# The last two experts' rows returned by one-hot products of rounded and low halves, with the table of pairs kept for six experts

## The chip, the cores and the metric

The kernel runs on one core of one Trainium2 chip. The metric is the time of one execution on the device in microseconds; the median of three runs is given for the kernel before.

## The reference, cut to what matters

One decoder layer on 8 sequences (b) of 128 tokens of width 128: causal self-attention with 16 heads, cross-attention to a context of 77 rows, and a mixture of 8 experts with two choices per token and a capacity of 160 rows per expert and choice. Each part is added to its input. The part that matters here is the last:

```python
for k in range(TOP_K):                      # 2 choices
    eid = top_k_idx[:, k]; ew = top_k_probs[:, k]
    ...
    valid = pos < capacity
    disp = zeros((E, capacity, D)).at[eid, pos_c].add(where(valid[:, None], x_flat, 0.0))
    gate = silu(einsum('ecd,efd->ecf', disp, wi_gate))
    up = einsum('ecd,efd->ecf', disp, wi_up)
    expert_out = einsum('ecf,edf->ecd', gate * up, wo)
    out = out + where(valid[:, None], ew[:, None] * expert_out[eid, pos_c], 0.0)
return x + out
```

So each token gets back two rows, one from each of its experts, each times its weight.

## The kernel before

The program is written by hand for five engines: each has its own list of instructions in program order, and they meet at semaphores.

**Ahead of the experts.** Attention runs in 32 steps of four heads. Behind it, batch by batch, come the cross-attention, the router and the choice of slots; GpSimd scatters each token's row (128 values, its weight, and the number of its destination) into a table in HBM, `dispatched_rows`, ordered by expert, 324 slots each. SyncE loads each expert's slots back into `dsp` or `dsp_filled` (`held(e)` in the code): three tiles (`NT`) of 108 partitions (`TILE`), each row with its weight in column `D` and its destination in column `D + 1`.

**The expert loop.** It has 8 x 4 steps; step i works on expert e = i // 4 and quarter f = i % 4 of its 512 hidden units (`FC` = 4). Products are made from halves: every operand is split into a high half, rounded to fp32r, and a low half, the remainder, and `split_mm` (L1086 to L1088) makes low x high, high x high and high x low. In step i TensorE makes the gate and up products (128x324 outputs) once the product of step i - 2 is done (`h_ok`), then the down product of step i - 3. ScalarE makes the silu (L749) and the high half of the hidden values (L758); VectorE makes gate times up (`hT`, L1059) and its low half (L1034). Between them stand each expert's steps at places given by `AT`: transposing the next rows in (L1328), their high and low halves (L714, L1028), turning the output back to rows (L723, L1370), and weighing them into `eo` on ScalarE (L738, `weigh`). The last expert's down product is made by rows in plain float32 from the unsplit weights (`down_last`, L1357).

The weights of experts 5 to 7 are split inside this loop: ScalarE makes their high halves at the steps in `HI_AT` (`late_hi`) and VectorE the low ones at those in `LO_AT` (`late_lo`, L987). The weights of the first five lie in `w_first`, high and low.

**The way back.** For experts 0 to 6 GpSimd scatters the weighed rows of `eo` into a second table in HBM, `pairs` (L585), three scatters per expert, one row per token and choice. When all have landed, the table is loaded into `y_sb` by four DMAs, two issued by SyncE (L446) and two by ScalarE (L766). The last expert's rows go another way: VectorE compares `token`, the number of every token, with the row's token (`one_hot`, L1047), six times 108x512, at steps 21 to 26; TensorE multiplies these one-hots with the rows of `eo` (L1404) in plain float32, 8 batches x 3 tiles. VectorE adds the sums of two batches at a time to `x2` (L1073), then the two halves of the table (L1078, L1079), and SyncE stores each pair of batches (L450).

Of the kernel before, what the change touches and what calls it, by code (L numbers as in the profile page):

```python
# [5 lines left out]
F32 = mybir.dt.float32  # L6
# [9 lines left out]
def decoder_layer(nc, x, ctxT, q_w, k_w, v_w, w_w, wk, wv, bv, wq, bq, woT, bo, gate_wT,  # L16
# [16 lines left out]
    WR = 5  # L33
# [35 lines left out]
    with ExitStack() as ctx:  # L69
# [127 lines left out]
        to_token = sb("to_token", [P, NT, B, T])  # L197
        dest = sb("dest", [P, NT], I32)
        dest_f = sb("dest_f", [P, NT])
# [24 lines left out]
        zeroed oh_slot_ok slotf_ok token_ok to_token_ok back_ps back_ok sum_ok stored""".split()  # L224
# [46 lines left out]
        HI_AT = {at: 3 * WR + 3 + i for i, at in enumerate((3, 5, 7, 14, 17))}  # L271
        LO_AT = {at: 3 * WR + i for i, at in enumerate((2, 4, 6, 8, 10, 12, 16, 19))}
# [93 lines left out]

        def held(e):

            return dsp_filled[:, e, :, :] if e < FILLED else dsp[:, e - FILLED, :, :]
# [7 lines left out]
        def _(sp):  # L377
# [76 lines left out]
        def _(pool):  # L454
# [126 lines left out]
            for e in range(LAST):  # L581
                for i in range(NT):
# [6 lines left out]
                        bounds_check=2 * N - 1, oob_is_err=False).then_inc(added[e % 2], 16)  # L589

        @block.scalar
        def _(act):
# [132 lines left out]
            def weigh(e):  # L725
# [3 lines left out]
                if e >= 2:  # L729
                    act.wait_ge(added[e % 2], 16 * NT * (e // 2))  # L730
                if e < FILLED:
                    act.wait_ge(rows_in[e], 32)
                for i in range(NT):
# [4 lines left out]
                    a.activation(eo[0:TILE, e % 2, i, :], src,  # L738
# [24 lines left out]
            for i in range(2):  # L763
                act.wait_ge(added[i], 16 * NT * ((LAST + 1 - i) // 2))
            for i in range(1, B // 2, 2):
                act.dma_start(y_sb[:, 2 * i:2 * i + 2, :, :], pairs_of[:, 2 * i:2 * i + 2, :, :]) \  # L766
                    .then_inc(y_in[i], 16)

        @block.vector
        def _(dve):  # L770
# [266 lines left out]
            def one_hot(i, b):  # L1037

                if b == 0:
                    if i == 0:  # L1040
                        dve.wait_ge(rows_in[LAST], 16)
                        dve.wait_ge(S["token_ok"], 1)
                        link(v.tensor_scalar(dest[0:TILE, :], held(LAST)[0:TILE, :, D + 1].bitcast(I32), 1, None,
                                             ALU.logical_shift_right))
                        link(v.tensor_copy(dest_f[0:TILE, :], dest[0:TILE, :]))
                half = slice(b, b + B // 2)
                v.tensor_scalar(to_token[0:TILE, i, half, :], token[0:TILE, half, :], dest_f[0:TILE, i:i + 1],  # L1047
                                None, ALU.is_equal).then_inc(S["to_token_ok"], 1)

            dispatch_lo(0)  # L1050
            for i in range(E * FC + 1):
# [13 lines left out]
                if ONE_HOT_AT <= i < ONE_HOT_AT + 2 * NT:  # L1065
                    one_hot((i - ONE_HOT_AT) // 2, (i - ONE_HOT_AT) % 2 * (B // 2))
                if i in LO_AT:
                    late_lo(LO_AT[i])

            for i in range(B // 2):  # L1070
                dve.wait_ge(S["back_ps"], i + 1)
                two = x2[:, 2 * i:2 * i + 2, :].rearrange("p b d -> p (b d)")
                v.tensor_tensor(two, two, ps[:, BACK[i], 0:2 * D], ALU.add).then_inc(S["back_ok"], 1)  # L1073
            for i in range(B // 2):
                dve.wait_ge(y_in[i], 16)
                dve.wait_ge(S["back_ok"], i + 1)
                two = x2[:, 2 * i:2 * i + 2, :]
# [373 lines left out]
```

## Time and profile before

| what | value |
|---|---|
| median of three runs | 219.88 us (219.81 to 221.48) |
| the profiled execution: its own time | 221.56 us |
| its span | 219.6 us |
| TensorE products busy | 197.0 us, 90% of the span |
| VectorE busy | 157.6 us, 72% |
| ScalarE busy | 147.3 us, 67% |
| GpSimd busy | 126.0 us, 57% |

A profile comes from one execution on the chip. Its span runs from the first to the last instruction, and the execution's own time has a little more around it. Engines are PE (TensorE), PEld (its weight loads), DVE (VectorE), ACT (ScalarE), POOL (GpSimd) and SP (SyncE); a q behind the name is the engine's queue of DMA issues. A row of the timeline has its start and duration in us; in brackets stands how long the engine was idle ahead of it and what ended that. Operations of an engine overlap by part of their latency, so the distance from start to start is often less than a duration. A float32 product shows as two records in the trace.

### The profile page before, as it was taken

To read this page: it belongs to the slowest core of one execution; us is meant where nothing else is said; L and a number is where in the kernel's file an instruction comes from. 1 tells how busy PE (TensorE), PEld (TensorE's weight loads), DVE (VectorE), ACT (ScalarE), POOL (GpSimd) and SP (SyncE) were. 2 spreads that over 40 slices of the span, in tenths; PEclk is the share of its full clock that TensorE was granted. 3 is DMA by queue.
4 is the path that set the end of the run, shared out by engine and by line. 5 is a ranking of instruction groups with operands and counts; after the bars stand their busy time and mean duration, and the time that the engine had idled before them with its cause. 6 is when DMAs were issued, how large, how long until landed. Compare 5 with 4: busy or idle time off the path is not lost.

```text
span 219.6 us, 5200 instructions
## 1 busy us (share of the span) xinstructions
PE 197.0 (90%) x1581; PEld 169.9 (77%) x1581; DVE 157.6 (72%) x657; ACT 147.3 (67%) x501; POOL 126.0 (57%) x181
## 2 busy tenths in 40 slices
PE   5889798999999989999999888869899999999870
PEld 5876677887887868888877667647599999999870
DVE  1816858647879977978798798576388888896035
ACT  3449855659969859969787596645188778776300
POOL 3473313457797886977858769753811455565500
PEclk9999999999999999999999999995899999999997
DMA  5999900003031004000130041020143400100045
GB/s 162 301 345 245 255 12 3 0 3 110 36 108 40 24 3 145 27 0 17 44 113 27 0 135 38 12 74 0 41 122 99 152 25 22 31 20 20 21 132 163
DMA packets 18182, 17.16 MB, mean 78 GB/s; under 512 B 2909, under 2 KB 13728, under 8 KB 18156
## 3 DMA queue, kind: packets, MB, share of 16 engines
q1 hardware_dynamic: 15276, 13.81, 20.8%
q0 software_dynamic: 1520, 1.98, 3.1%
q10 hardware_dynamic: 1360, 1.05, 1.6%
q8 instruction: 13, 0.21, 0.4%
q14 instruction: 13, 0.11, 0.1%
HBM read 11.94 MB, written 5.15 MB: 78 GB/s over the span
## 4 chain that ended last, share of the span: by engine, by line
PE 45%; POOL 15%; DVE 15%; issue 13%; ACT 5%; DMA 4%; POOLq 1%; SPq 0%; DVEq 0%; ACTq 0%
PE ps L1086 9%; PE ps L1088 8%; PE ps L1087 8%; POOL p_sb L567 5%; PE ps L1169 5%; POOL dispatched_rows L558 4%; POOL w_lo L514 2%; DVE rows L929 2%; DVE sbase L946 2%; PE ps L1263 2%; ACT p_sb L644 2%; DMA y_sb<-pairs 2%; PE ps L1178 2%; DMA qkw_sb<-k_w 2%; PE ps L1153 2%
## 5 line engine op out<-in xcount | busy, mean ns | idle before, releaser
L644 ACT ACTIVATE p_sb<-s_sb,smin 128x128 f32<-128x128 f32 x128 | 49.9, 397 | 4.1 <-DVE smin L837 3.9
L567 POOL TENSOR_TENSOR p_sb<-p_sb,sinv 128x512 f32<-128x512 f32 x32 | 34.0, 1063 | 27.8 <-DVE sinv L846 27.6
L837 DVE CUSTOM_DVE_ANT_0 s_sb<-ps,causal 128x128 f32<-128x128 f32 x128 | 29.4, 284 | 12.5 <-PE ps L1169 12.5
L623 ACT COPY qk_sb<-ps 128x512 f32<-128x512 f32 x32 | 18.7, 584 | 22.1 <-PE ps L1088 21.7
L644 ACT ACTIVATION_READ_ACCUMULATOR p_sb<-s_sb,smin 128x1 f32 x128 | 24.8, 194 | 0.0
L585 POOL DMA_INDIRECT pairs<-eo,dsp x15 | 15.7, 1043 | 13.7 <-ACT eo L738 10.7
L1086 PE MATMUL ps<-xnT_lo,qkw_hi 128*128 128x256 f32 x64 | 21.1, 330 | 1.3 <-issue 0.9
L1195 PE MATMUL ps<-pT_sb,v_sb 128*64 128x128 f32 x256 | 21.0, 285 | 0.1
L1178 PE MATMUL ps<-ident,p_sb 128*128 128x128 f32 x128 | 19.5, 274 | 0.9 <-POOL p_sb L567 0.9
L514 POOL TENSOR_TENSOR w_lo<-w_raw,w_hi 128x512 fp32r<-128x512 f32 x15 | 19.6, 1306 | 0.0
L558 POOL DMA_INDIRECT dispatched_rows<-rows,slot x16 | 17.0, 1062 | 4.4 <-POOL rows L554 2.7
L1169 PE MATMUL ps<-qk_sb 64*128 64x128 f32 x256 | 18.6, 285 | 0.7 <-ACT qk_sb L623 0.7
L1087 PE MATMUL ps<-xnT_hi,qkw_hi 128*128 128x256 f32 x64 | 18.4, 288 | 0.0
L1088 PE MATMUL ps<-xnT_hi,qkw_lo 128*128 128x256 f32 x64 | 18.3, 287 | 0.0
L1169 PEld LDWEIGHTS ps<-qk_sb 64*128 64x128 f32 x256 | 15.5, 187 | 3.5 <-ACT qk_sb L623 1.2
L749 ACT ACTIVATE sg<-ps 128x324 f32<-128x324 f32 x32 | 14.3, 447 | 5.3 <-PE ps L1088 4.5
L1195 PEld LDWEIGHTS ps<-pT_sb,v_sb 128*64 128x64 f32 x256 | 13.3, 136 | 5.1 <-issue 3.2
L1178 PEld LDWEIGHTS ps<-ident,p_sb 128*128 128x128 f32 x128 | 14.9, 141 | 2.6 <-POOL p_sb L567 1.3
L1263 PE MATMUL ps<-ww_sb,yT_sb 128*128 128x128 f32 x128 | 15.9, 276 | 0.7 <-DVE oh L940 0.7
L1034 DVE TENSOR_TENSOR hT_lo<-hT,hT_hi 128x324 fp32r<-128x324 f32 x28 | 13.8, 493 | 3.7 <-ACT hT_hi L758 3.6
L1059 DVE TENSOR_TENSOR hT<-ps,sg 128x324 f32<-128x324 f32 x28 | 13.7, 490 | 3.2 <-ACT sg L749 2.0
L1263 PEld LDWEIGHTS ps<-ww_sb,yT_sb 128*128 128x128 f32 x128 | 15.0, 192 | 1.1 <-ACT yT_sb L630 1.1
(191 smaller groups left out, 558.5 us busy)
## 6 DMA issues: line engine op xcount, KB each, us to landing
w_raw<-wgT SPq DMA_DIRECT2D x8, 256.0 KB, 2.9
w_raw<-wuT SPq DMA_DIRECT2D x8, 256.0 KB, 3.2
w_raw<-wdT SPq DMA_DIRECT2D x8, 256.0 KB, 3.7
dispatched_rows<-blank SPq DMA_DIRECT2D x3, 438.8 KB
pairs<-blank SPq DMA_DIRECT2D x1, 1024.0 KB, 9.1
dsp<-dispatched_rows SPq DMA_DIRECT2D x6, 164.5 KB
x_sb<-x SPq DMA_DIRECT2D x4, 128.0 KB, 4.8
vw_sb<-v_w SPq DMA_DIRECT2D x1, 512.0 KB, 6.5
```

Source lines behind the costliest of these rows:

```text
L514: g.tensor_tensor(split_w(1, e, k), w_raw[:, e % 2, k, :], split_w(0, e, k).bitcast(F32), ALU.subtract).then_inc(S["w_lo_ok"], 1)
L558: pool.indirect_dma_start(out=disp, out_offset=bass.IndirectOffsetOnAxis(ap=slot[:, b, c:c + 1], axis=0), in_=rows[:, b % 2, c, :], in_off ...
L567: g.tensor_tensor(p_sb[:, n % 4, :, :], p_sb[:, n % 4, :, :], sinv[:, n % 4, :].unsqueeze(2).to_broadcast([P, GH, T]), ALU.mult) \
L644: last = a.activation(p_sb[:, n % 4, h, :], s_sb[:, n % 2, h, :], ACT.Exp, bias=smin[:, n % 4, h:h + 1], scale=-1.0, accum_out=ssum[:, n % ...
L837: last = v.tensor_tensor_reduce(out=s_sb[:, n % 2, h, :], in0=ps[:, SC[n % 3], h * T:(h + 1) * T], in1=causal[:, :], scale=S_SCALE, scalar ...
L1086: mm(out_ap, w_hi_ap, m_lo_ap, start=start, stop=False)
L1087: mm(out_ap, w_hi_ap, m_hi_ap, start=False, stop=False)
L1088: return mm(out_ap, w_lo_ap, m_hi_ap, start=False, stop=stop)
L1169: last = mm(ps[:, SC[(2 * m + r) % 3], i * T:(i + 1) * T], unit[rows_r, 0, :], unit[rows_r, 1, :], start=True, stop=True)
L1178: last = nc.tensor.transpose(ps[:, PT, j * T:(j + 1) * T], p_sb[:, n % 4, j, :], ident[:, :])
L1195: last = mm(ps[r:r + DV, YB, col:col + T], v_sb[:, b % 2, GH * g + j, :], pT_sb[:, n % 2, j, :], start=True, stop=True)
L1263: last = mm(ps[:, m, 0:D], yT_sb[:, b % 2, p, :], ww_sb[:, p, :], start=(p == 0), stop=(p == NP - 1))
```

## The change

- Experts 6 and 7 (`BY_PE`) both go back by one-hot products; the table `pairs` is written by experts 0 to 5 alone (`IN_TABLE` = 6), so GpSimd issues 18 scatters where it issued 21.
- A one-hot is written as fp32r, and the weighed rows of experts 6 and 7 as a high half (rounded by ScalarE as it weighs them) beside a low half, 256 columns in all, in memory that held split weights of experts 0 and 1 (`halves_of`, `one_hot_of`). The low halves are made by six operations on VectorE behind the loop (L1093). TensorE then makes 2 x 8 x 3 products of 256 columns; the two halves are summed by VectorE.
- There are twelve one-hot operations on VectorE, six per expert, at steps 5 to 25, with a wait for the last expert's rows ahead of the first. The late high and low halves of the weights stand at other steps.
- All four loads of the table are issued by SyncE. GpSimd adds the table's two halves (L610), and VectorE makes three additions per pair of batches: the high halves' sums, the low halves' sums, the table.

```diff
+        BY_PE = [E - 2, E - 1]
+        IN_TABLE = E - len(BY_PE)
-        ONE_HOT_AT, BACK = 5 * FC + 1, GATE + UP
+        ONE_HOT_AT = {i: j for j, i in enumerate((5, 7, 8, 10, 11, 13, 16, 17, 19, 21, 24, 25))}
...
-        HI_AT = {at: 3 * WR + 3 + i for i, at in enumerate((3, 5, 7, 14, 17))}
-        LO_AT = {at: 3 * WR + i for i, at in enumerate((2, 4, 6, 8, 10, 12, 16, 19))}
+        HI_AT = {at: 3 * WR + 3 + i for i, at in enumerate((7, 10, 13, 16, 20))}
+        LO_AT = {at: 3 * WR + i for i, at in enumerate((2, 4, 6, 9, 12, 15, 18, 22))}
...
+        def halves_of(e, j):
+            return w_first[1][0:TILE, BY_PE.index(e), j, 0:2 * D]
+        def one_hot_of(e, j, half):
+            if e == LAST:
+                return to_token[0:TILE, j, half * B // 2:(half + 1) * B // 2, :]
+            return w_first[0][0:TILE, half, j, :].rearrange("p (b t) -> p b t", t=T)
...
-                sp.wait_ge(added[i], 16 * NT * ((LAST + 1 - i) // 2))
-            for i in range(0, B // 2, 2):
+                sp.wait_ge(added[i], 16 * NT * ((IN_TABLE + 1 - i) // 2))
+            for i in range(B // 2):
                 sp.dma_start(y_sb[:, 2 * i:2 * i + 2, :, :], pairs_of[:, 2 * i:2 * i + 2, :, :]) \
...
-            for e in range(LAST):
+            for e in range(IN_TABLE):
...
+            for i in range(B // 2):
+                pool.wait_ge(y_in[i], 16)
+                one, other = (y_sb[:, 2 * i:2 * i + 2, k, :] for k in range(2))
+                g.tensor_tensor(one, one, other, ALU.add).then_inc(S["table_ok"], 1)
...
+            def one_hot(i):
+                which, rest = divmod(i, 2 * NT)
+                e, (j, half) = BY_PE[1 - which], divmod(rest, 2)
+                if rest == 0:
+                    dve.wait_ge(rows_in[e], 16)
+                    dve.wait_ge(S["token_ok"], 1)
+                    if e != LAST:
+                        dve.wait_ge(S["oT_ps"], 2)
+                    link(v.tensor_scalar(dest[0:TILE, which, :], held(e)[0:TILE, :, D + 1].bitcast(I32), 1, None,
+                                         ALU.logical_shift_right))
+                    link(v.tensor_copy(dest_f[0:TILE, which, :], dest[0:TILE, which, :]))
+                v.tensor_scalar(one_hot_of(e, j, half), token[0:TILE, half * B // 2:(half + 1) * B // 2, :],
+                                dest_f[0:TILE, which, j:j + 1], None, ALU.is_equal).then_inc(S["to_token_ok"], 1)
...
+            for e in BY_PE:
+                for i in range(NT):
+                    dve.wait_ge(S["eo_ok"], NT * e + (i + 1 if e == LAST else NT))
+                    src = ps[0:TILE, LAST_B[i], 0:D] if e == LAST else ps[0:TILE, OUT_B, i * D:(i + 1) * D]
+                    v.scalar_tensor_tensor(out=halves_of(e, i)[:, D:2 * D], in0=src,
+                                           scalar=held(e)[0:TILE, i, D:D + 1],
+                                           in1=halves_of(e, i)[:, 0:D].bitcast(F32), op0=ALU.mult,
+                                           op1=ALU.subtract).then_inc(S["eo_lo_ok"], 1)
...
+                link(v.tensor_tensor(two, two, back[:, :, 0, :], ALU.add))
+                link(v.tensor_tensor(two, two, back[:, :, 1, :], ALU.add))
+                dve.wait_ge(S["table_ok"], i + 1)
+                v.tensor_tensor(two, two, y_sb[:, 2 * i:2 * i + 2, 0, :], ALU.add).then_inc(S["sum_ok"], 1)
...
+            for which, e in enumerate(BY_PE):
+                pe.wait_ge(S["eo_lo_ok"], NT * (which + 1))
+                pe.wait_ge(S["to_token_ok"], 4 * NT)
+                for i in range(B // 2):
+                    for b in (2 * i, 2 * i + 1):
+                        for j in range(NT):
+                            half, at = divmod(b, B // 2)
+                            last = mm(ps[:, BACK[i], b % 2 * 2 * D:(b % 2 + 1) * 2 * D],
+                                      one_hot_of(e, j, half)[:, at, :], halves_of(e, j),
```

VectorE, expert loop, steps 5 to 7, before (`hT` is gate times up, `hT_lo` its low half, `w_later` the late weights' low half):

```order
L1059 TENSOR_TENSOR hT<-ps,sg 128x324
L1034 TENSOR_TENSOR hT_lo<-hT,hT_hi 128x324
L1059 TENSOR_TENSOR hT<-ps,sg 128x324
L1034 TENSOR_TENSOR hT_lo<-hT,hT_hi 128x324
L987 TENSOR_TENSOR w_later<-w_raw,w_later 128x512
L1059 TENSOR_TENSOR hT<-ps,sg 128x324
L1034 TENSOR_TENSOR hT_lo<-hT,hT_hi 128x324
```

VectorE, the same three steps after:

```order
L1077 TENSOR_TENSOR hT<-ps,sg 128x324
L1050 TENSOR_TENSOR hT_lo<-hT,hT_hi 128x324
L1062 TENSOR_SCALAR dest<-dsp 108x3
L1064 CAST dest_f<-dest 108x3
L1065 TENSOR_SCALAR to_token<-token,dest_f 108x512
L1077 TENSOR_TENSOR hT<-ps,sg 128x324
L1050 TENSOR_TENSOR hT_lo<-hT,hT_hi 128x324
L1003 TENSOR_TENSOR w_later<-w_raw,w_later 128x512
L1077 TENSOR_TENSOR hT<-ps,sg 128x324
L1050 TENSOR_TENSOR hT_lo<-hT,hT_hi 128x324
L1065 TENSOR_SCALAR to_token<-token,dest_f 108x512
```

A one-hot with its two small operations now stands in step 5 and a second one-hot in step 7; ahead of the products of steps 6 and 8 nothing of this kind stood before.

VectorE, the end of its list before (`h_last` are the last expert's hidden values, `x` is `x2`):

```order
L1059 TENSOR_TENSOR h_last<-ps,sg 128x324 x3
L1073 TENSOR_TENSOR x<-x,ps 128x256 x4
L1078 TENSOR_TENSOR x<-x,y_sb 128x256
L1079 TENSOR_TENSOR x<-x,y_sb 128x256
L1078 TENSOR_TENSOR x<-x,y_sb 128x256
L1079 TENSOR_TENSOR x<-x,y_sb 128x256
```

VectorE, the end of its list after (`w_lo` is the memory of `halves_of`):

```order
L1077 TENSOR_TENSOR h_last<-ps,sg 128x324 x3
L1093 SCALAR_TENSOR_TENSOR w_lo<-ps,dsp,w_lo 108x128 x6
L1101 TENSOR_TENSOR x<-x,ps 128x256
L1102 TENSOR_TENSOR x<-x,ps 128x256
L1104 TENSOR_TENSOR x<-x,y_sb 128x256
L1101 TENSOR_TENSOR x<-x,ps 128x256
L1102 TENSOR_TENSOR x<-x,ps 128x256
L1104 TENSOR_TENSOR x<-x,y_sb 128x256
```

The four additions from PSUM stood together ahead of the table's eight; now each pair of batches has two from PSUM and one from the table, and six low halves stand ahead of them all.

TensorE, the end of its list before (`w_later` are split weights, `w_raw` unsplit ones):

```order
L1086 MATMUL ps<-dT_lo,w_later 128x324
L1087 MATMUL ps<-dT_hi,w_later 128x324
L1088 MATMUL ps<-dT_hi,w_later 128x324
L1370 MATMUL ps<-ident,oT 108x128 x3
L1357 MATMUL ps<-w_raw,h_last 108x128 x12
L1404 MATMUL ps<-eo,to_token 128x128 x24
```

TensorE, the end of its list after (`w_hi` is the memory of expert 6's one-hots):

```order
L1111 MATMUL ps<-dT_lo,w_later 128x324
L1112 MATMUL ps<-dT_hi,w_later 128x324
L1113 MATMUL ps<-dT_hi,w_later 128x324
L1395 MATMUL ps<-ident,oT 108x128 x3
L1382 MATMUL ps<-w_raw,h_last 108x128 x12
L1431 MATMUL ps<-w_lo,w_hi 128x256 x24
L1431 MATMUL ps<-w_lo,to_token 128x256 x24
```

The 24 products of 128 columns at the end are now 48 of 256, expert 6's first.

## Rows read from the trace of the kernel before

**Rows 1.** Busy time by stretch; last columns: TensorE clock, DMA share, GB/s.
```profile
191.00:197.00 6.00, 6.00 (x44) 5.98 (x44) 5.62 (x15) 4.75 (x14) 2.99 (x4) 1.00 0.10 27
...
166.50:167.00 0.50, 0.50 (x5) 0.50 (x5) 0.37 (x2) 0.34 (x2) 0.00 (x0) 1.00 0.10 34
```

**Rows 2.** The chain that ended last, its end: start us, us, what.
```profile
207.67 2.69 DMA pairs<-eo,dsp
210.38 3.73 DMA y_sb<-pairs
214.13 0.44 DVE x L1078
...
216.98 0.42 DVE x L1079
```

**Rows 3.** Timeline of the tail: start us, us, engine, line, operation.
```profile
202.00 0.99 POOL L585 DMA_INDIRECT pairs<-eo,dsp  x1 [0.30 <-issue]
...
203.67 2.78 PE L1357 MATMUL ps<-w_raw,h_last 128*108 128x128 f32 x24
...
206.12 0.88 ACT L738 ACTIVATE eo<-ps,dsp 108x128 f32<-108x128 f32 x3 [1.36 <-PE ps L1357]
...
207.10 5.60 PE L1404 MATMUL ps<-eo,to_token 108*128 108x128 f32 x48 [0.64 <-issue]
...
208.71 0.42 DVE L1073 TENSOR_TENSOR x<-x,ps 128x256 f32<-128x256 f32 x1 [4.60 <-PE ps L1404]
...
214.59 0.43 DVE L1079 TENSOR_TENSOR x<-x,y_sb 128x256 f32<-128x256 f32 x1
```

**Rows 4.** Landing times of y_sb's loads; SyncE's queue, the loads of the rows.
```profile
DMA to landing us min/median/max: 3.7/4.3/4.9
...
161.50 2.10 SPq L432 DMA_DIRECT2D dsp<-dispatched_rows  x5
```

**Rows 5.** Timeline of TensorE in the attention part, products of 128x256, first and last of eleven.
```profile
15.53 0.28 PE L1087 MATMUL ps<-xnT_hi,qkw_hi 128*128 128x256 f32 x1
...
16.70 0.28 PE L1088 MATMUL ps<-xnT_hi,qkw_lo 128*128 128x256 f32 x1
```

**Rows 6.** Timeline of VectorE in the expert loop.
```profile
166.79 0.49 DVE L1059 TENSOR_TENSOR hT<-ps,sg 128x324 f32<-128x324 f32 x1
...
171.51 0.68 DVE L987 TENSOR_TENSOR w_later<-w_raw,w_later 128x512 fp32r<-128x512 f32 x1
172.11 0.48 DVE L1059 TENSOR_TENSOR hT<-ps,sg 128x324 f32<-128x324 f32 x1
...
190.56 0.16 DVE L1043 TENSOR_SCALAR dest<-dsp 108x3 int32<-108x3 int32 x1
...
191.07 0.49 DVE L1047 TENSOR_SCALAR to_token<-token,dest_f 108x512 f32<-108x512 f32 x1
191.47 0.49 DVE L1059 TENSOR_TENSOR hT<-ps,sg 128x324 f32<-128x324 f32 x1
```

**Rows 7.** Timeline of TensorE in the expert loop.
```profile
168.13 0.31 PE L1086 MATMUL ps<-dT_lo,w_hi 128*128 128x324 f32 x1
...
172.28 0.31 PE L1088 MATMUL ps<-hT_hi,w_lo 128*128 128x324 f32 x1
172.65 0.42 PE L1086 MATMUL ps<-dT_lo,w_hi 128*128 128x324 f32 x1
```

**Rows 8.** Groups by line: a page row, then duration ns min/median/max of single lines.
```profile
L567 POOL TENSOR_TENSOR p_sb<-p_sb,sinv 128x512 f32<-128x512 f32 x32 | 34.0, 1063 | 27.8 <-DVE sinv L846 27.6
...
L1047 DVE TENSOR_SCALAR to_token<-token,dest_f x6: 476/478/486, 191.1 to 198.2; 108x512 f32<-108x512 f32 x6
...
L981 DVE CAST w_hi<-w_raw x15: 392/415/1078, 32.4 to 118.1; 128x512 fp32r<-128x512 f32 x15
...
L946 DVE SCALAR_TENSOR_TENSOR sbase<-idxf,base_row x8: 148/1108/1224, 60.1 to 151.9; 128x2 f32<-128x2 f32 x8
...
L919 DVE SCALAR_TENSOR_TENSOR x<-ps,s2inv,x x8: 339/350/352, 54.0 to 148.8; 128x128 f32<-128x128 f32 x8
```

More of the change, by code:

```diff
@@ L196, in decoder_layer @@
         token = sb("token", [P, B, T])
-        to_token = sb("to_token", [P, NT, B, T])
-        dest = sb("dest", [P, NT], I32)
-        dest_f = sb("dest_f", [P, NT])
+        to_token = sb("to_token", [P, NT, B, T], F32R)
+        dest = sb("dest", [P, 2, NT], I32)
+        dest_f = sb("dest_f", [P, 2, NT])
         h_last = sb("h_last", [P, FC, SLOTS])
@@ L737, in weigh @@
                         src = ps[0:TILE, LAST_B[i], 0:D]
-                    a.activation(eo[0:TILE, e % 2, i, :], src,
+                    a.activation(eo[0:TILE, e % 2, i, :] if e < IN_TABLE else halves_of(e, i)[:, 0:D], src,
                                  ACT.Copy, scale=held(e)[0:TILE, i, D:D + 1]).then_inc(S["eo_ok"], 1)
@@ L761, in _ @@
                     late_hi(HI_AT[i])
[L763 to L767, printed above, removed]
         @block.vector
@@ L1064, in _ @@
                 expert_steps(2 * i + 1, (("lo", dispatch_lo),))
-                if ONE_HOT_AT <= i < ONE_HOT_AT + 2 * NT:
-                    one_hot((i - ONE_HOT_AT) // 2, (i - ONE_HOT_AT) % 2 * (B // 2))
+                if i in ONE_HOT_AT:
+                    one_hot(ONE_HOT_AT[i])
                 if i in LO_AT:
                     late_lo(LO_AT[i])
+            for e in BY_PE:
[6 more added lines that the diff above has]
+                                           op1=ALU.subtract).then_inc(S["eo_lo_ok"], 1)
             for i in range(B // 2):
+                two = x2[:, 2 * i:2 * i + 2, :]
+                back = ps[:, BACK[i], :].rearrange("p (b h d) -> p b h d", b=2, h=2)
                 dve.wait_ge(S["back_ps"], i + 1)
[L1072 to L1077, printed above, removed]
-                link(v.tensor_tensor(two, two, y_sb[:, 2 * i:2 * i + 2, 0, :], ALU.add))
-                v.tensor_tensor(two, two, y_sb[:, 2 * i:2 * i + 2, 1, :], ALU.add).then_inc(S["sum_ok"], 1)
+                link(v.tensor_tensor(two, two, back[:, :, 0, :], ALU.add))
+                link(v.tensor_tensor(two, two, back[:, :, 1, :], ALU.add))
+                dve.wait_ge(S["table_ok"], i + 1)
+                v.tensor_tensor(two, two, y_sb[:, 2 * i:2 * i + 2, 0, :], ALU.add).then_inc(S["sum_ok"], 1)
         @block.tensor
@@ L1398, in _ @@
             pe.wait_ge(S["h_ok"], E * FC)
-            pe.wait_ge(S["eo_ok"], NT * E)
-            pe.wait_ge(S["to_token_ok"], 2 * NT)
-            for i in range(B // 2):
-                for b in (2 * i, 2 * i + 1):
-                    for j in range(NT):
-                        last = mm(ps[:, BACK[i], b % 2 * D:(b % 2 + 1) * D], to_token[0:TILE, j, b, :],
-                                  eo[0:TILE, LAST % 2, j, :], start=(j == 0), stop=(j == NT - 1))
-                last.then_inc(S["back_ps"], 1)
+            for which, e in enumerate(BY_PE):
[7 more added lines that the diff above has]
+                                      one_hot_of(e, j, half)[:, at, :], halves_of(e, j),
+                                      start=(which == 0 and b % 2 == 0 and j == 0),
+                                      stop=(which == 1 and b % 2 == 1 and j == NT - 1))
+                    if e == LAST:
+                        last.then_inc(S["back_ps"], 1)
 def kernel(**inputs):
```

16 lines of the change are left out of this document (3 added, 13 removed).

## The prediction

> **What bounds the kernel now.** I read three views. First the table of stages, to see which engine is full where: in the expert loop (191 to 197 us) TensorE is busy all 6.00 us and VectorE 5.62 us [rows 1]. So there are two regimes: a loop that TensorE bounds, with VectorE close behind, and a tail that is a chain of latencies. Then the chain of waits, read from its end [rows 2]: expert 6's last scatter into the table leaves GpSimd at 207.67 and lands 2.69 us later; then the table is read back, 3.73 us; then eight additions run from 214.13, the last starting at 216.98 and lasting 0.42, so all adding ends at 217.40. The last store and the end of the program take the 2.2 us to 219.6; no computing engine but VectorE stands in these rows. Third, the timeline of the tail [rows 3], to see what is idle beside that chain: TensorE's one-hot pass of expert 7 (48 records, 5.60 us) starts at 207.10 and its sums are in at 212.7, before the table is there. The table of the last-but-one expert's rows sets the end, and TensorE has room beside it.
>
> **The change, part by part.** The profiled execution took 221.56 us for a span of 219.6 (1.96 us lie around it); the median of the three runs is 219.88. I work out a difference in the profiled execution and take it off the median.
>
> *The table path.* Only experts 0 to 5 go into the table. Expert 5's last scatter is issued at 202.00 [rows 3]; with the 2.69 us of the last one [rows 2] it lands at 204.7. The four loads, now all on SyncE, are issued from there. In the trace of before the four landed between 3.7 and 4.9 us after their issue [rows 4]. Its issues of this kind take SyncE 2.10 us for five [rows 4], so the fourth leaves 1.3 us behind the first. That puts the first at 208.4 and the last at 209.7 to 210.9. GpSimd, which has nothing else left, adds the two halves of each pair: 128x256 is not in the trace; half of the 128x512 product's 1.06 us [rows 8] is 0.53, and the whole 1.06 is the upper bound. With 0.53 the first sum is there at 208.9 and the last by 211.4, with 1.06 at 209.5 and by 212.7. They are needed at 211.1, 212.4, 213.6 and 214.9 (below). So 5.7 us of the old chain come off the path, and what is late next is TensorE and VectorE.
>
> *The one-hot passes.* Before: 24 float32 products of 128 columns, 48 records in 5.60 us, 0.113 from start to start. Now: 2 experts x 8 batches x 3 tiles = 48 products of 256 columns in fp32r. In the attention part such products of 128x256 stand in a row of eleven from 15.53 to 16.70 [rows 5]: 1.17 / 10 = 0.117 us from start to start. So 48 x 0.117 = 5.6 us: twice the rows for the same time. They start earlier: TensorE's last products of expert 7 end at 206.45 (203.67 + 2.78), where the old pass waited for expert 7's weighed rows until 207.10. The new pass begins with expert 6, whose rows ScalarE weighs ahead of expert 7's (206.12), behind the transposes that TensorE makes ahead of its last products (203.67), and whose three low halves cost VectorE about 0.35 us each (the nearest shape, L919 [rows 8]): all while TensorE is busy. I take 206.4. Expert 7's high halves come at 206.12 + 0.88 = 207.0, its low halves by 207.5, and TensorE wants them only at 206.4 + 24 x 0.117 = 209.2: hidden, with 1.7 us to spare. The first pair of batches is complete after 30 products: 206.4 + 3.51 = 209.91. Before, VectorE started 0.25 us after the last record of the pair (207.10 + 12 x 0.113 = 208.46, first add at 208.71 [rows 3]). So VectorE starts at 210.16. The other pairs follow every 6 x 0.117 = 0.70 us, faster than VectorE takes them.
>
> *The final additions.* Each pair now has three additions of 128x256 in a row (high, low, table). A dependent one starts 0.46 us after the one before it (214.13 to 214.59), an independent one 0.35 us after (214.59 to 214.94) [rows 2, 3]. So 0.46 + 0.46 + 0.35 = 1.27 us per pair, and the last ends at 210.16 + 3 x 1.27 + 0.92 + 0.42 = 215.31, against 217.40. **Gain 2.09 us.** The four additions of expert 7's sums, once hidden under the table's latency, are now on the path; that is why not all 5.7 us come back. The bounds: if TensorE starts only at 207.1, as before, the gain is 1.4; if the additions from PSUM were as quick as independent ones (0.35), it would be up to 2.9. The stores keep their 2.2 us.
>
> *The loop.* VectorE gets twelve one-hots in place of six, and the order changes. The first stands in step 5 and has two small operations ahead of it; with them it took 0.91 us (190.56 to 191.47), by itself 0.40 from start to start (191.07 to 191.47) [rows 6], for a duration of 0.48 [rows 8]. The usual operation of 324 columns lasts 0.48 to 0.49 as well, so 0.40 too; a late low half takes 0.60 (171.51 to 172.11) [rows 6]. Writing it rounded is not in the trace; the copy L981 writes 512 rounded columns in 0.39 to 0.42 [rows 8], while two-source operations of 512 last 0.68 (171.51). I take 0.40; the bounds are 0.40 and 0.60. An expert's four steps cost VectorE eight products and remainders and one dispatch remainder, 3.6 us; with two late low halves and two one-hots (steps 4 to 7, the small operations included) 6.1, with one and three (8 to 11) 5.4, with two and one (12 to 15) 5.2, with one and three and the small ones (16 to 19) 5.9, later 4.6 or less. TensorE's expert has 42 records (36 products, 6 transposes), and 44 are at work in the 6.00 us of rows 1: just under 6 us. So VectorE is nearly full for 16 steps. What counts is its lag: TensorE's step i needs the product of step i-2. Followed through: if VectorE had no time to spare ahead of the product of step 6 (166.79), the 0.91 move its end to 166.79 + 0.91 + 0.49 = 168.19 [rows 6]; TensorE wants it at 168.13, where its step 8 starts [rows 7]: late by 0.1 at most. ScalarE's own wait then absorbs most of the delay. The one stall that the loop has now comes with a late low half in step 8: TensorE goes from 172.28 to 172.65 instead of 0.15 us later, because the product of step 9 starts at 172.11 and ends at 172.59 [rows 6, 7]. The change puts a one-hot (0.40) where that low half (0.60) stood, so the stall of 0.22 should all but go. Against that stand two or three places with under 0.1 us of slack. I take 0.1 us gained, with bounds of 0.3 gained and 1.0 lost. The low halves are still in time: expert 5's are done in step 6, expert 6's in step 15 and expert 7's in step 22, ahead of steps 20, 24 and 28.
>
> *The rows of expert 7.* The first one-hot waits for its rows. They are the last of five loads issued from 161.50 over 2.10 us [rows 4]; the DMA share is down to 0.10 in 166.5 to 167 [rows 1], so they have landed about 166.5. VectorE comes to them at 166.6. Cost 0 to 0.2; I take 0.
>
> *A lock.* The operation L946, of two columns, takes 0.148 us at least but 1.108 at the median [rows 8]: VectorE's operations with both operands in SBUF are held while GpSimd computes. L919, whose operand comes from PSUM, stays at 0.34 to 0.35. The third addition of each pair is of the first kind, and GpSimd's four new additions end near the first of them (211.1): a hold of 0 to 0.5 us, of which I take 0 since they should be over by then. The Trainium skill has this as a rule (SBUF — State Buffer, section "SBUF: two separate sides"): VectorE with two SBUF inputs and a reading GpSimd operation exclude each other for a whole instruction. The trace agrees for L946. By that rule a meeting at 211.1 would add up to 0.5 us (217.7 becomes 218.2).
>
> The Trainium skill (TensorE: Matmul & The Clock Gate, section "Wait — 56ns, not 53.3ns?") gives N columns at 2.4 GHz plus 2.5 ns from start to start, so an estimated 0.109 us for 256 columns. The rows show 0.117, so the measured one stands; by the rule VectorE would start 30 x 0.008 = 0.24 us sooner.
>
> **Sum:** -2.09 (tail) - 0.1 (loop) = -2.19: 219.4 in the profiled execution, **217.7** against the median of 219.88.
>
> **The rivals.**
> *VectorE falls behind in the loop.* For it: 6.1 us of work against 6.0 in steps 4 to 7, and a load that lands at about the moment when it is asked for. If the rows come 0.5 us late, or one-hots cost 0.60 (12 x 0.2 = 2.4 us more, of which the fuller steps pass on about half), TensorE loses 0.5 to 1.5: 218.2 to 219.2. Against: lag up to 1.3 us is covered, and ScalarE sets the pace there.
> *The one-hots are held by GpSimd's scatters*, which ends slower. Place: steps 5 to 25, where ten of the twelve one-hots meet scatters of 1.0 to 1.3 us. If each is held like L946, 0.6 us or more, steps 4 to 23 cost VectorE 27 + 6 = 33 us against TensorE's 30: 3 us lost or more, less 2.1 gained: 220.8, up to 223. It decides from 0.6 us per one-hot. Against: the six one-hots of before lasted 0.476 to 0.486 with scatters beside them [rows 8].
> *The table is last again.* If the four loads on one queue landed one after another, 3.7 us each, the last would come at 219.5 and the end 3 us later than before: 223. Against: the four of before ran beside each other, and the slowest still landed 4.9 us after its issue [rows 4]; one behind another they would have needed far more.
> *The rounded products are no quicker*: at float32's 0.227 us per 128 columns the passes would take 22 us. Rows 5 speak against it.
>
> **How the numbers follow.** Forecast (with 217.1 to 218.2 as its own range): 0.76. VectorE behind in the loop: 0.15. Scatters hold the one-hots: 0.05. Table last, or products no quicker: 0.04 together. The range of 217.0 to 219.1 leaves the last two out, and a little below. A change of under 1% (2.2 us) is about what a measurement of this kernel can't tell from none: 217.68 lies in the middle of the forecast's own range, so faster by over 1% gets somewhat over half of 0.76, 0.45; within 1% 0.48; slower 0.07.
>
> **What would show it.** Right: the passes of 48 products start by 206.5 and take 5.7 us; VectorE's first final addition near 210.2, pairs 1.27 us apart, none waiting for GpSimd or DMA; table loads issued near 204.7; one-hots at 0.48; TensorE's loop no longer than before. Wrong: TensorE waiting for VectorE around 168 or 178; one-hots of 0.6 us or more; VectorE's first one-hot waiting for the DMA; table additions that hold the third addition.

## The result, and the profile after

The changed kernel takes 219.49 us at the median of 20 runs (217.58 to 221.30); over the same number of runs the kernel before takes 220.95 us (219.63 to 222.89). The ratio is 0.9926 with a 95% interval from 0.9896 to 0.9955: faster, by 0.7%. The medians, here and below, are of all runs, while the ratios leave out the slow ones, over 1.5% above the fastest of their kernel. Forecast were 217.7 us and a range of 217.0 to 219.1; the measured time lies outside it. Set against 220.95 in place of the 219.88 of three runs, the forecast difference of 2.19 us would have meant 218.76, still 0.7 us too low.

The profiled executions show where the time went, if each is cut at the same two instructions: "the loop" runs from the start of VectorE's dispatch remainder of expert 1 to the start of expert 7's first row product on TensorE, "the tail" from there to the end of the last addition.

| stretch | before | after | difference |
|---|---|---|---|
| up to the loop | 159.66 | 157.77 | -1.89 |
| the loop | 44.01 | 45.40 | +1.39 |
| the tail | 13.73 | 11.73 | -2.00 |
| last stores | 2.2 | 2.2 | 0.0 |
| span | 219.6 | 217.1 | -2.5 |

**The tail** came out as worked out. The timeline after, to be read against [rows 3]:

```profile
203.17 2.78 PE L1382 MATMUL ps<-w_raw,h_last 128*108 128x128 f32 x24
...
203.82 1.75 SPq L463 DMA_DIRECT2D y_sb<-pairs  x4
...
205.71 3.12 PE L1431 MATMUL ps<-w_lo,w_hi 108*128 108x256 f32 x24
205.96 0.87 DVE L1093 SCALAR_TENSOR_TENSOR w_lo<-ps,dsp,w_lo 108x128 fp32r<-108x128 f32 x3 [0.80 <-ACT w_lo L759]
207.51 2.12 POOL L610 TENSOR_TENSOR y_sb<-y_sb 128x256 f32<-128x256 f32 x3 [5.04 <-DMA y_sb<-pairs]
...
208.67 2.99 PE L1431 MATMUL ps<-w_lo,to_token 108*128 108x256 f32 x24
209.58 0.42 DVE L1101 TENSOR_TENSOR x<-x,ps 128x256 f32<-128x256 f32 x1 [2.75 <-PE ps L1431]
210.03 0.42 DVE L1102 TENSOR_TENSOR x<-x,ps 128x256 f32<-128x256 f32 x1
210.15 0.73 POOL L610 TENSOR_TENSOR y_sb<-y_sb 128x256 f32<-128x256 f32 x1 [0.52 <-DMA y_sb<-pairs]
210.49 0.68 DVE L1104 TENSOR_TENSOR x<-x,y_sb 128x256 f32<-128x256 f32 x1
211.09 0.41 DVE L1101 TENSOR_TENSOR x<-x,ps 128x256 f32<-128x256 f32 x1
...
214.48 0.42 DVE L1104 TENSOR_TENSOR x<-x,y_sb 128x256 f32<-128x256 f32 x1
```

The reader is to see four things. The pass begins 2.54 us after expert 7's row products (forecast 2.73), and both experts take from 205.71 to 211.66. VectorE's first addition comes 6.41 us after those products (forecast 6.49). GpSimd's additions take 0.73 us each (forecast 0.53, at most 1.06), the last from 210.15 to 210.88. And the first third addition, at 210.49, lasts 0.68 us where its fellows last 0.42: it ends 0.29 us after GpSimd's. This is the hold that the forecast priced at 0 to 0.5 us and took as 0.

**The loop** lost 1.39 us, where 0.1 was to be gained. The timeline around step 7:

```profile
164.27 0.48 DVE L1050 TENSOR_TENSOR hT_lo<-hT,hT_hi 128x324 fp32r<-128x324 f32 x1
...
165.88 0.17 DVE L1062 TENSOR_SCALAR dest<-dsp 108x3 int32<-108x3 int32 x1 [1.12 <-DMA dsp<-dispatched_rows]
...
166.09 0.31 PE L1113 MATMUL ps<-hT_hi,w_lo 128*128 128x324 f32 x1
...
166.69 0.48 DVE L1077 TENSOR_TENSOR hT<-ps,sg 128x324 f32<-128x324 f32 x1
...
167.32 0.39 PE L1111 MATMUL ps<-dT_lo,w_hi 128*128 128x324 f32 x1 [0.92 <-DVE hT L1077]
```

VectorE is done at 164.75, waits 1.12 us for the last expert's rows, and the product of step 6 stands behind the one-hot. TensorE, which normally starts a product every 0.148 us, goes from 166.09 to 167.32: 1.08 us lost. The chain of waits names what came last:

```profile
161.35 4.50 DMA dsp<-dispatched_rows
165.88 0.18 DVE dest L1062
```

The last of the loads was issued at 161.35 and woke VectorE 4.50 us later. By then hardly anything had been moving for a while, as the busy time by stretch shows (last columns: clock, DMA share, GB/s):

```profile
164.50:165.00 0.50, 0.50 (x5) 0.50 (x4) 0.26 (x1) 0.23 (x1) 0.00 (x0) 1.00 0.16 41
165.00:165.50 0.50, 0.50 (x6) 0.48 (x5) 0.00 (x0) 0.50 (x3) 0.00 (x0) 1.00 0.04 9
165.50:166.00 0.50, 0.50 (x6) 0.50 (x5) 0.12 (x1) 0.41 (x3) 0.00 (x0) 1.00 0.00 0
```

Two smaller gaps of 0.21 and 0.28 us stand at 177.87 and 184.23; the one of 0.22 us at 172.65 before [rows 7] is gone.

**The part ahead of the loop** does the same work, and was 1.89 us shorter. The first score products start at 14.21 us before and at 12.21 after:

```profile
9.48 0.41 PE L1087 MATMUL ps<-xnT_hi,qkw_hi 128*128 128x256 f32 x1
9.69 0.41 PE L1088 MATMUL ps<-xnT_hi,qkw_lo 128*128 128x256 f32 x1
...
11.59 0.28 PE L1088 MATMUL ps<-xnT_hi,qkw_lo 128*128 128x256 f32 x1
11.71 0.28 PE L1086 MATMUL ps<-xnT_lo,qkw_hi 128*128 128x256 f32 x1
...
14.21 1.16 PE L1169 MATMUL ps<-qk_sb 64*128 64x128 f32 x16 [0.68 <-ACT qk_sb L623]
```

These are of before. After:

```profile
8.17 0.28 PE L1112 MATMUL ps<-xnT_hi,qkw_hi 128*128 128x256 f32 x1
8.30 0.28 PE L1113 MATMUL ps<-xnT_hi,qkw_lo 128*128 128x256 f32 x1
...
12.21 1.16 PE L1194 MATMUL ps<-qk_sb 64*128 64x128 f32 x16 [0.68 <-ACT qk_sb L644]
```

Up to 11.40 us the products start 0.21 us apart before, and 0.12 from 11.59 on; after, they are 0.12 to 0.13 us apart from 8.17 on. At 0.21 us, 256 columns go by at 1.2 GHz, half the full clock. The profile's clock column says 1.00 in both; the durations (0.41 and 0.28) tell them apart. In the 14 profiles of this study the score products start at 12.2 to 12.6 us in ten and at 14.0 to 14.4 in four, whatever the kernel. So a difference of two single spans here can hold up to 2 us that no edit made, and 1.89 of the 2.5 us in the table are not the change's.

### The profile page after: what moved, and what is told of

Same layout as the page of the kernel before. It is cut to its first block, busy times and chain, and to the rows that moved or that the text cites. A ratio compares the mean times of both kernels' runs of the same rounds, so it can differ in the third digit from the quotient of the medians.

```text
span 217.1 us, 5208 instructions
## 1 busy us (share of the span) xinstructions
PE 195.5 (90%) x1581; PEld 168.1 (77%) x1581; DVE 161.6 (74%) x671; ACT 147.5 (68%) x501; POOL 126.8 (58%) x182
## 4 chain that ended last, share of the span: by engine, by line
PE 38%; DVE 17%; POOL 17%; issue 13%; DMA 6%; ACT 5%; SPq 2%; POOLq 0%; DVEq 0%; ACTq 0%
PE ps L1111 7%; PE ps L1113 6%; PE ps L1112 6%; POOL dispatched_rows L575 6%; POOL p_sb L584 6%; PE ps L1194 5%; DMA qkw_sb<-k_w 3%; POOL w_lo L531 2%; DVE rows L945 2%; DVE sbase L962 2%; DMA dsp<-dispatched_rows 2%; PE ps L1288 2%; ACT p_sb L665 2%; PE ps L1431 2%; PE ps L1203 2%
## 5 line engine op out<-in xcount | busy, mean ns | idle before, releaser
L1111 PE MATMUL ps<-xnT_lo,qkw_hi 128*128 128x256 f32 x64 | 20.5, 321 | 1.5 <-issue 0.9
L602 POOL DMA_INDIRECT pairs<-eo,dsp x12 | 12.8, 1068 | 11.1 <-ACT eo L759 8.6
L1111 PEld LDWEIGHTS ps<-xnT_lo,qkw_hi 128*128 128x128 f32 x64 | 12.0, 188 | 4.4 <-issue 1.5
```

The source lines that it names most:

```text
L1111: mm(out_ap, w_hi_ap, m_lo_ap, start=start, stop=False)
```

## The experiments

Three theories were on trial for the loop: R, the first one-hot waits for the last expert's rows; S, the late halves of the weights at their new steps cost it; L, VectorE has too much to do. Each kernel's times were taken beside the kernel before on the same chip; the figures stand together behind the experiments.

**again**: the changed kernel once more, no edit.

> The changed kernel itself once more. Three theories are on trial for the loop, which took 1.4 us longer than before in the profile of the changed kernel (from VectorE's first dispatch remainder of expert 1 to the first row product of expert 7: 45.4 us where it was 44.0). Theory R (the rows): the first one-hot, in step 5, stands on VectorE and waits for the last expert's rows; TensorE runs out behind it, about 1 us. Theory S (the splits): the late halves of the weights at their new steps cost it. Theory L (the load): twelve one-hots are too much for VectorE. By R the wait returns here, 0.8 to 1.3 us long, at the same place, and the loop again takes 45.2 to 45.6; by S and L the loop is as long but the wait need not be. The tail, from that row product to the end of the last addition, takes 11.7 us as in the first profile (13.7 before).

Its time is 219.27 us (ratio 0.9922), as in the first measurement. But the wait did not return: the loop took 44.23 us. R's expectation of the same wait missed. The reason stands ahead of the loop's start:

```profile
155.01 0.47 PE L1112 MATMUL ps<-dT_hi,w_hi 128*128 128x324 f32 x1
155.28 0.47 PE L1113 MATMUL ps<-dT_hi,w_lo 128*128 128x324 f32 x1
```

In this execution TensorE ran its first expert products 0.27 us apart, where the first profile of the changed kernel has 0.148. The granted clock of 154 to 157.9 us was 0.50 (1.2 GHz) here and 1.00 there; TensorE was busy in all of 156 to 157.9 before it rose. From expert 0's dispatch remainder to expert 1's went 5.51 us instead of 3.97. VectorE therefore came to the one-hot 1.5 us later, counted from that remainder (at 166.43). The loads were not held back like this: the last was issued 7.83 us behind the remainder, 7.55 in the first profile, and its semaphore was full at 165.82. So R's wait is a race between the loads and the loop: what the clock costs here, ahead of the stretch called the loop, the wait does not cost again.

**hots_from_9**: the one-hots later.

```diff
-        ONE_HOT_AT = {i: j for j, i in enumerate((5, 7, 8, 10, 11, 13, 16, 17, 19, 21, 24, 25))}
+        ONE_HOT_AT = {i: j for j, i in enumerate((9, 10, 11, 13, 14, 16, 17, 19, 20, 21, 24, 25))}
```

> The twelve one-hots stand at steps 9 to 25 instead of 5 to 25, four to five steps later for the first; all else as changed. Theory R: no wait for the rows, TensorE's gap of 1.08 us near step 7 is gone, the loop takes 44.3 to 44.6 us, 0.8 to 1.1 less than as changed. Theory S: nothing moves, 45.4. Theory L: the load in steps 9 to 17 is denser, so the loop is as long as changed or longer, 45.4 to 46.

217.64 us, 1.6 less than the changed kernel beside it at the median and 1.2 by the ratios; the loop took 44.10 us, a little under what R says, with no wait for a DMA. R holds. One gap of 0.38 us is new, at 172.76, where a late low half and the first one-hot share step 9:

```profile
171.12 0.49 DVE L1065 TENSOR_SCALAR to_token<-token,dest_f 108x512 fp32r<-108x512 f32 x1
171.53 0.68 DVE L1003 TENSOR_TENSOR w_later<-w_raw,w_later 128x512 fp32r<-128x512 f32 x1
172.13 0.49 DVE L1077 TENSOR_TENSOR hT<-ps,sg 128x324 f32<-128x324 f32 x1
```

**old_splits**: the late halves back at their steps of before.

```diff
-        HI_AT = {at: 3 * WR + 3 + i for i, at in enumerate((7, 10, 13, 16, 20))}
-        LO_AT = {at: 3 * WR + i for i, at in enumerate((2, 4, 6, 9, 12, 15, 18, 22))}
+        HI_AT = {at: 3 * WR + 3 + i for i, at in enumerate((3, 5, 7, 14, 17))}
+        LO_AT = {at: 3 * WR + i for i, at in enumerate((2, 4, 6, 8, 10, 12, 16, 19))}
```

> The late high and low halves of the weights stand at their steps of before (high 3, 5, 7, 14, 17; low 2, 4, 6, 8, 10, 12, 16, 19), the one-hots as changed. Theory S: the loop takes 44.2 us. Theory R: the gap at the rows stays, 1.0 to 1.3 us, and the loop takes 45.2 to 46. Theory L: VectorE's load comes together in steps 8 and 10, and the loop takes over 46.

220.81 us (ratio 0.9987), the loop 46.31 us. S falls: the new steps save time. The rows' gap is there (1.01 us), but the loop is longer than R allows, and only L had over 46. L has a part: at 172.73, behind the one-hot and the low half that share step 8, TensorE loses 0.36 us, and where a one-hot with its small operations and a late low half follow each other in step 16, which L had not named, it loses 0.98 us:

```profile
184.25 0.49 DVE L1065 TENSOR_SCALAR w_hi<-token,dest_f 108x512 fp32r<-108x512 f32 x1
184.65 0.68 DVE L1003 TENSOR_TENSOR w_later<-w_raw,w_later 128x512 fp32r<-128x512 f32 x1
185.25 0.49 DVE L1077 TENSOR_TENSOR hT<-ps,sg 128x324 f32<-128x324 f32 x1
```

**before_hot5**: the kernel before, with its six one-hots at steps 5, 7, 8, 10, 11 and 13, nothing else.

```diff
-        ONE_HOT_AT, BACK = 5 * FC + 1, GATE + UP
+        ONE_HOT_AT, BACK = {i: j for j, i in enumerate((5, 7, 8, 10, 11, 13))}, GATE + UP
```

> The kernel before with one thing alone: its six one-hots of the last expert stand at steps 5, 7, 8, 10, 11, 13 instead of 21 to 26. Theory R: VectorE's first one-hot waits for the rows, TensorE gets a gap of 0.5 to 1.2 us near step 7 that the kernel before has not, and the loop takes 44.7 to 45.4 us where it took 44.0; the whole 0.5 to 1.2 us more than before. Theories S and L: 44.0 to 44.3, no more than 0.3 us over before.

222.09 us against 220.99 (ratio 1.0055, interval 1.0023 to 1.0086); the loop took 44.86 us, a gap of 0.61 us stands behind a wait of 0.65 us for the rows. The early place alone makes the kernel before slower by 1.1 us, as R says. In the profiles 0.85 us of it stand in the loop; the tail of this one is 0.44 us longer as well, with the same instructions as before, so not all of the 1.1 is shown to be the wait's.

**rows_first**: the one-hots stay in step 5, their rows come sooner.

```diff
-            for e in range(FILLED, E):
+            for e in [FILLED, E - 1] + list(range(FILLED + 1, E - 1)):
                 sp.dma_start(held(e)[0:TILE],
```

> The changed kernel, its one-hots at step 5 as changed, but SyncE loads the last expert's rows second of the six instead of last, so that they land about 1.6 us sooner. Theory R: the wait for them on VectorE is gone (up to 0.1 us left), and so is TensorE's gap of about 1 us near step 7; the loop takes 44.3 to 44.6 us where it took 45.4 when the wait was there; the whole about 1 us less than as changed, 218.3. If the one-hots themselves were what costs, the loop would stay at 45.4.

218.84 us (ratio 0.9869, interval 0.9795 to 0.9942, wide since it rests on four runs of this kernel). The profile answers more sharply: expert 7's rows were complete at 163.08, VectorE takes the one-hot up at 164.67 with no wait, TensorE has no gap but one of 0.29 us at 183.07, and the loop takes 44.24 us. So twelve one-hots from step 5 cost the loop 0.2 us; the rest of the 1.4 went with the wait.

**float32_passes**: what the rounded and low halves are worth.

```diff
-                    a.activation(eo[0:TILE, e % 2, i, :] if e < IN_TABLE else halves_of(e, i)[:, 0:D], src,
+                    a.activation(eo[0:TILE, e % 2, i, :], src,
...
-                            last = mm(ps[:, BACK[i], b % 2 * 2 * D:(b % 2 + 1) * 2 * D],
-                                      one_hot_of(e, j, half)[:, at, :], halves_of(e, j),
+                            last = mm(ps[:, BACK[i], b % 2 * 2 * D:b % 2 * 2 * D + D],
+                                      one_hot_of(e, j, half)[:, at, :].bitcast(F32),
+                                      eo[0:TILE, e % 2, j, :],
```

> Both experts' rows go back by plain float32 products of 128 columns: no low halves (the six operations on VectorE and the second addition of each pair are left out), all else as changed. It prices the halves. At the 0.227 us that such a product took before, 48 take 10.9 us instead of 5.6, the first pair is complete 3.2 us later and TensorE then sets the pace of the pairs (1.36 us each): the tail from the first row product of expert 7 to the end of the last addition takes 14.5 us, 2.8 more than as changed; the whole 2.5 to 3 us more. If instead VectorE's three additions per pair are what bounds the changed tail whatever TensorE does, dropping one of them gives back 1.8 us and the tail takes 12 us or less.

222.32 us (ratio 1.0060), and a tail of 14.42 us for the 14.5 expected:

```profile
206.16 5.52 PE L1421 MATMUL ps<-eo,w_hi 108*128 108x128 f32 x48
211.52 5.52 PE L1421 MATMUL ps<-eo,to_token 108*128 108x128 f32 x48
213.06 0.42 DVE L1092 TENSOR_TENSOR x<-x,ps 128x256 f32<-128x256 f32 x1 [9.08 <-PE ps L1421]
```

The passes take 10.9 us instead of 5.95, and VectorE waits for each pair. Without the halves, moving expert 6 off the table would have been slower than the kernel before, in the tail alone by 0.7 us (14.42 for 13.73).

**dve_adds**: GpSimd's additions left out, VectorE adds both halves of the table.

> GpSimd's four additions are left out; VectorE adds both halves of the table itself, four additions per pair. If VectorE's chain of dependent additions (0.46 us each) is the bound of the tail, it takes 4 x 0.46 = 1.8 us more, less 0.3 us since no addition of GpSimd then holds one of VectorE's: 13.2 us against 11.7. If the wait for GpSimd or the table were the bound, it would take 11.7 or less.

221.54 us (ratio 1.0005), the tail 13.31 us for the 13.2 expected: one dependent addition more per pair costs 0.46 us each time. The profiled execution took 223.98 us, above the median, but what it has more stands ahead of the loop (162.46 us up to there); by the ratios this kernel takes 1.7 us more than the changed one, and its tail takes 1.6 more. From its first addition on, VectorE's chain of additions is the bound of the tail; what stands ahead of that addition is TensorE's.

**two_queues**: two of the table's loads from ScalarE again.

> Two of the table's four loads are issued by ScalarE, as before; all else as changed. If the table is hidden, as I hold, nothing moves: tail 11.4 to 11.8 us, the whole within 0.3 us of the changed kernel. If the single queue delays the table so that it takes part in the end, the tail gets 0.3 us or more shorter.

219.03 us (ratio 0.9912), the tail 11.52 us: no difference. The one queue costs nothing against this way of using two: ScalarE, busy with expert 7's rows, issued its loads only at 205.79 and 206.17, and the last landed no sooner (210.38, against 210.09 after). In this profile the loop took 44.50 us and the rows' wait was 0.2 us only: the rows came 3.77 us after the last issue, with no late clock. So the landing itself varies too.

**table_first**: hots_from_9, and VectorE adds the table of two pairs ahead of the sums.

```diff
+            TABLE_FIRST = (0, 1)
+            for i in TABLE_FIRST:
+                dve.wait_ge(S["table_ok"], i + 1)
+                two = x2[:, 2 * i:2 * i + 2, :]
+                link(v.tensor_tensor(two, two, y_sb[:, 2 * i:2 * i + 2, 0, :], ALU.add))
```

> The one-hots from step 9 as in the run before (hots_from_9), and VectorE adds the table of the first two pairs to x2 while it waits for TensorE's sums, so that these pairs have two additions behind the sums instead of three. If the tail is VectorE's chain of additions, it gets 2 x 0.46 = 0.9 us shorter: 10.6 us against 11.5, and the whole about 216.7 us where hots_from_9 had 217.6. If the stores or the table bound the end, nothing moves.

217.77 us; the tail took 11.32 us, 0.15 less and not 0.9. The two early additions took 1.82 us together where two dependent ones elsewhere take 0.88, beside GpSimd's own, and the first addition of a sum came 7.16 us behind the row products where hots_from_9 has 6.40; that eats the 0.9 but for 0.15:

```profile
209.12 1.82 DVE L1101 TENSOR_TENSOR x<-x,y_sb 128x256 f32<-128x256 f32 x2 [1.66 <-POOL y_sb L610]
210.97 0.42 DVE L1107 TENSOR_TENSOR x<-x,ps 128x256 f32<-128x256 f32 x1
```

**gpsimd_to_x2**: the same aim, but GpSimd adds the table of these two pairs into x2, so that VectorE has only additions with an operand in PSUM there.

```diff
+                if i in TABLE_FIRST:
+                    two = x2[:, 2 * i:2 * i + 2, :]
+                    pool.wait_ge(S["x2_ok"], B)
+                    link(g.tensor_tensor(one, one, other, ALU.add))
+                    g.tensor_tensor(two, two, one, ALU.add).then_inc(S["table_ok"], 1)
+                    continue
```

> One-hots from step 9; for the first two pairs GpSimd adds the table on into x2 (six additions of 0.73 us on GpSimd instead of four), so VectorE has two additions for these pairs, both with one operand in PSUM. In table_first VectorE's two early additions, both operands in SBUF, took 1.82 us beside GpSimd's and pushed the chain back. If that hold was why nothing came of it, the tail is now 2 x 0.46 = 0.9 us shorter than in hots_from_9: 10.6 us against 11.5, and the whole 216.7. If GpSimd is too slow for it, VectorE waits for table_ok and the tail stays at 11.2 to 11.5.

217.71 us, the tail 11.14 us: 0.33 less, not 0.9, near what the second case of the expectation says. VectorE's additions now last 0.42 us beside GpSimd's, so the hold is gone, but for the second pair VectorE waits for GpSimd:

```profile
208.62 0.74 POOL L615 TENSOR_TENSOR x<-x,y_sb 128x256 f32<-128x256 f32 x1
209.31 1.42 POOL L617 TENSOR_TENSOR y_sb<-y_sb 128x256 f32<-128x256 f32 x2
209.46 0.42 DVE L1110 TENSOR_TENSOR x<-x,ps 128x256 f32<-128x256 f32 x1 [0.49 <-POOL x L615]
```

**hots_from_10** and **both_10** (that and gpsimd_to_x2 together).

> One-hots at steps 10 to 25, none in step 9, where in hots_from_9 a late low half and the first one-hot with its small operations stood together and TensorE had a gap of 0.38 us. If that crowding is the cause, the gap goes and the loop takes 43.7 to 43.8 us instead of 44.1; if the load of twelve one-hots as such is too much, the gap comes back later and the loop stays at 44.1 or more.

> gpsimd_to_x2 and hots_from_10 together: loop 43.8 us and tail 10.6, the whole 216.3 to 216.5, 2.1% under the kernel before, if each of the two does what is expected of it.

The hoped-for gain missed in both; hots_from_10's second case is what came. The gap at step 9's product went, but gaps of 0.22 and 0.19 us came back later, and the loops took 44.29 and 44.28 us. With the late halves at their new steps and no wait for the rows (again, rows_first, hots_from_9 and these two) the load of twelve one-hots costs the loop 0.1 to 0.3 us. The tail of both_10 took 10.88 us for 10.6. The times are 219.67 us (0.9886) and 218.14 us (0.9881), no better than hots_from_9.

| kernel | median us | before beside it | ratio (95%) | loop | tail |
|---|---|---|---|---|---|
| before | 220.95 | | | 44.01 | 13.73 |
| after | 219.49 | 220.95 | 0.9926 (0.9896 to 0.9955) | 45.40 | 11.73 |
| again | 219.27 | 220.99 | 0.9922 (0.9884 to 0.9959) | 44.23 | 11.47 |
| hots_from_9 | 217.64 | 220.99 | 0.9868 (0.9821 to 0.9914) | 44.10 | 11.47 |
| old_splits | 220.81 | 220.99 | 0.9987 (0.9947 to 1.0028) | 46.31 | 11.87 |
| before_hot5 | 222.09 | 220.99 | 1.0055 (1.0023 to 1.0086) | 44.86 | 14.17 |
| float32_passes | 222.32 | 221.42 | 1.0060 (1.0031 to 1.0090) | 45.85 | 14.42 |
| dve_adds | 221.54 | 221.42 | 1.0005 (0.9968 to 1.0042) | 44.25 | 13.31 |
| two_queues | 219.03 | 221.42 | 0.9912 (0.9876 to 0.9949) | 44.50 | 11.52 |
| table_first | 217.77 | 221.42 | 0.9849 (0.9804 to 0.9893) | 44.06 | 11.32 |
| rows_first | 218.84 | 221.44 | 0.9869 (0.9795 to 0.9942) | 44.24 | 11.96 |
| gpsimd_to_x2 | 217.71 | 221.44 | 0.9860 (0.9807 to 0.9912) | 44.08 | 11.14 |
| hots_from_10 | 219.67 | 221.44 | 0.9886 (0.9840 to 0.9932) | 44.29 | 11.96 |
| both_10 | 218.14 | 221.44 | 0.9881 (0.9829 to 0.9932) | 44.28 | 10.88 |

The versions with the one-hots from step 9 beat the kernel before. Their ratios are 0.6 to 0.8% under the changed kernel's, but only table_first's interval lies clear of its; among them the intervals don't tell a best one.

## Why the prediction was right or wrong

**The rows of expert 7: wrong, and this is the step that failed.** "so they have landed about 166.5" and "Cost 0 to 0.2; I take 0" rested on a DMA share that was down to 0.10 in 166.5 to 167 [rows 1]. But 0.10 is not nothing: 34 GB/s stand beside it. The same half microsecond cut into 40 slices, and the packets of the queue that brings the rows:

```profile
GB/s 0 125 0 0 0 0 250 0 0 0 0 250 0 0 0 0 250 0 0 0 0 125 0 0 0 0 125 0 0 0 0 125 0 0 0 0 125 0 0 0
q1 hardware_dynamic: 13, 0.02, 9.5%
```

The rows come in up to the end of it. Their last packet (1560 bytes) ended at 167.02, and the semaphore that VectorE would have waited for was full at 167.75, 4.53 us after the issue at 163.22. For a VectorE that comes at 166.6 this is a wait of 1.15 us, which is what the profile after has (1.12); the landing that the forecast took would have been 3.3 us after the issue. In the fourteen profiles the semaphore of the last load is full 3.7 to 4.7 us after its issue, and 0.3 to 0.7 us after its last packet of rows. Where VectorE waited, it was 4.50 us in the profile after, 4.14 in before_hot5, 4.59 in old_splits, 4.35 in float32_passes and 3.77 in two_queues. TensorE lost 1.08 us behind this wait, of a loop that took 1.39 us more, where 0.1 less was forecast. The rival "VectorE falls behind in the loop" named the mechanism ("if the rows come 0.5 us late") and gave it 0.15; it is what happened. Three experiments bear it out: moved back (hots_from_9) or with its rows fed sooner (rows_first) the loop is at 44.1 to 44.2, and the early place alone slows the kernel before (before_hot5).

**The load of the loop: right in kind.** One-hots written as fp32r last 0.48 us, as taken. In the profile after, eight of the twelve ran beside a scatter of GpSimd's, in whole or in part, and kept 0.48 us; a ninth, at 178.14, lasted 0.68, and why that one alone is not shown. Without the rows' wait the loop is 0.1 to 0.3 us longer than before instead of 0.1 shorter: the term was mis-sized, inside its bounds. The prediction's stall at 172.65 went, as it said, but two other places gave way, at 177.87 and 184.23, for 0.21 and 0.28 us; the forecast had counted "two or three places with under 0.1 us of slack" and given them no price.

**The tail: right**, 2.00 us for 2.09. Its terms: VectorE's start 6.41 us after the row products for 6.49; pairs 1.25 us apart for 1.27; the hold 0.26 us for 0. GpSimd's additions were mis-sized (0.73 us for 0.53) at no cost but that hold. The hold was the term that could go either way, and it did: the first third addition lasted 0.42 us in again and hots_from_9, 0.68 after, 0.82 in old_splits and 0.90 in rows_first, by whether it met one of GpSimd's additions, which start as the loads of the table land.

**The table: right.** It was off the path with one queue or two (two_queues), and the three additions in a row per pair set the pace (dve_adds), as long as TensorE's passes are as quick as these (float32_passes).

**The number.** Two things made 217.7 too low. It was taken off a median of three runs, 219.88, where twenty give 220.95; the three runs themselves reached from 219.81 to 221.48, and the prediction's range had no room for that. From 220.95 the same range would reach from 218.1 to 220.2 and hold the measured time, but by luck, with the rows as wrong as they are. And the loop's step cost up to 1.4 us. Taking the stretches of the two profiles alone, the change gives 2.00 - 1.39 = 0.6 us; the medians say 1.5, by the ratio 1.6 (0.0074 x 220.95). Part of this difference has its reason in again and two_queues, where the rows are not waited for, or only 0.2 us. How often each happens, and so whether that is all of it, stays open, as single profiles don't tell it.

## What to carry to other kernels

When an operation with a wait is moved ahead in a queue, the arrival it waits for has to be timed from its issue to the moment the waiting engine goes on. If the trace of before has no waiter for that load, read the queue that brings it to its last packet, not to the fall of the DMA share, add what a semaphore takes behind the last packet (0.3 to 0.7 us here), and put the spread of the landings into the range. Cut profiles at the same instructions and compare the stretches, since spans of one execution each may differ by 2 us for other reasons. And ask of each of two engines that work side by side whether both read SBUF with all operands.

## What was not expected of the hardware

- TensorE's clock at the start makes two groups of executions, with the first score products at 12.2 to 12.6 us or at 14.0 to 14.4: 256-column products still start 0.21 us apart up to 11.40 us in the kernel before, which is of the second group, and 0.12 to 0.13 from 8.17 on in the changed one, which is of the first. The clock column of the profile reads 1.00 for both, so the spacing has to be read.
- A VectorE addition of 128x256 with both operands in SBUF waits for a GpSimd addition that is running (0.68 to 0.91 us for 0.42, 1.82 us for two), while additions with one operand in PSUM keep their 0.42 us beside it, and GpSimd's keep 0.74. Where GpSimd's addition comes second, it is the one that is held: in again two of them, the second starting just behind VectorE's addition at 212.32, take 1.69 us together, where two take 1.42 in gpsimd_to_x2. The forecast drew on the Trainium skill for this (SBUF — State Buffer, section "SBUF: two separate sides"), and the traces here agree with it.
- A load's last packets and its semaphore come late: in the profile after, the DMA share was 0.04 from 165.0 on, the last packet of rows ended at 165.39, and the waiting engine went on at 165.88.
